# Reductions on the unnormalized row, one scaling pass instead of two, and all first-matmul evacuations on ScalarE, in a recurrent layer with an int8 product

**Profile.** The page is one execution under the profiler, slowest core; times in us unless marked ns, Lnnn a source line. Parts: engine busy times, 40 slices in busy tenths (PEclk is TensorE's granted clock), DMA queues, the critical chain, the costliest instruction groups (busy, mean ns, idle before and its releaser), DMA issues.

```text
span 2771.9 us, 32539 instructions; the slowest of 8 cores (2752.8 to 2771.9 us)
## 1 busy us (share of the span) xinstructions
PE 1936.5 (70%) x11392; PEld 1207.0 (44%) x11392; DVE 1028.2 (37%) x2090; ACT 1010.1 (36%) x1605; POOL 456.2 (16%) x200
## 2 busy tenths in 40 slices
PE   0358777777787777777877777777777777787761
PEld 0135444444454444444444444444444444454430
DVE  1223333444433334444333344443333444433332
ACT  2122333444333333443333344433333344433333
POOL 0001122111111221111112211201122111111220
PEclk9999888888888888888888888889888888898985
DMA  5200011111100111111000000000000000000000
GB/s 144 79 20 2 15 31 31 31 31 31 31 19 13 31 31 31 31 31 31 23 9 31 31 31 31 31 31 31 1 31 31 31 31 31 31 31 1 31 16 31
DMA packets 23376, 83.88 MB, mean 30 GB/s; under 512 B 3248, under 2 KB 3248, under 8 KB 23216
## 3 DMA queue, kind: packets, MB, share of 16 engines
q1 hardware_dynamic: 14336, 47.72, 5.5%
q0 software_dynamic: 8880, 34.08, 4.2%
HBM read 48.24 MB, written 33.56 MB: 30 GB/s over the span
## 4 chain that ended last, share of the span: by engine, by line
PE 39%; ACT 20%; DVE 19%; issue 15%; POOL 3%; DMA 3%; DVEq 1%; ACTq 0%; SPq 0%; POOLq 0%
PE psm L393 24%; PE psm L429 8%; ACT big L586 3%; DVE big L590 3%; DVE big L593 3%; POOL Ab L446 3%; ACT big L612 3%; ACT big L625 3%; DVE stats L616 3%; DVE big L547 3%; ACT big L606 2%; DVE big L533 2%; ACT big L528 2%; PE pstx L350 2%; PE pstq L369 2%
## 5 line engine op out<-in xcount | busy, mean ns | idle before, releaser
L515 PE MATMUL psm<-big,wbh 128*128 128x256 bf16 x4096 | 586.0, 297 | 307.1 <-DVE big L533 221.0
L515 PEld LDWEIGHTS psm<-big,wbh 128*128 128x128 bf16 x4096 | 426.1, 106 | 420.8 <-issue 334.5
L393 PE MATMUL psm<-wch,big 128*128 128x512 bf16 x2048 | 497.7, 387 | 0.4 <-POOL big L560 0.3
L438 ACT ACTIVATE Ab<-psm,zcol,stats 128x512 f32<-128x512 f32 x128 | 99.3, 776 | 591.8 <-PE psm L429 587.6
L515 PE MATMUL psm<-big,wbl 128*128 128x256 bf16 x2048 | 313.3, 304 | 0.0
L393 PEld LDWEIGHTS psm<-wch,big 128*128 128x128 bf16 x2048 | 204.0, 100 | 244.4 <-issue 17.5
L446 POOL TENSOR_TENSOR Ab<-Ab,csbc 128x1024 f32<-128x1024 f32 x64 | 150.3, 2349 | 726.0 <-ACT Ab L438 726.0
L409 DVE SCALAR_TENSOR_TENSOR big<-psm,big 128x512 f32<-128x512 f32 x128 | 88.6, 692 | 478.5 <-PE psm L393 475.2
L429 PE MATMUL psm<-qrs,big 128*128 128x512 bf16 x1024 | 244.2, 382 | 6.0 <-ACT Ab L438 5.2
L515 PEld LDWEIGHTS psm<-big,wbl 128*128 128x128 bf16 x2048 | 224.5, 110 | 49.1
L393 PE MATMUL psm<-wcl,big 128*128 128x512 bf16 x1024 | 242.3, 379 | 0.0
(11 more groups left out here) (73 smaller groups left out, 1835.0 us busy)
## 6 DMA issues: line engine op xcount, KB each, us to landing
big<-x SPq DMA_DIRECT2D x32, 1024.0 KB, 8.2
y<-big POOLq DMA_DIRECT2D x32, 1024.0 KB, 5.3
big<-wbT SPq DMA_DIRECT2D x1, 4096.0 KB, 24.4
big<-wcT SPq DMA_DIRECT2D x1, 4096.0 KB, 16.8
big<-rhs SPq DMA_DIRECT2D x1, 4096.0 KB, 15.1
gbc<-gamma SPq DMA_DIRECT2D x1, 512.0 KB, 7.0
bbc<-beta SPq DMA_DIRECT2D x1, 512.0 KB, 9.7
ccbc<-bc SPq DMA_DIRECT2D x1, 512.0 KB, 12.6
```

The source lines that it names most:

```text
L393: e.matmul(psm2[b][:, 0:512], hh[pp][:, kk * CT + ii * 128: kk * CT + (ii + 1) * 128], ww[:, kk * D + nn * 512: kk * D + (nn + 1) * 512], ...
L438: e.activation(Ab[:, ii * D + nn * 512: ii * D + (nn + 1) * 512], psm3[:, 0:512], AF.Identity, bias=zcol[:], scale=s),
L515: st=(idx == 0), sp=(idx == nmm - 1): e.matmul(psm1[b][:, 0:CT], w[:, kk * D + jj * 128: kk * D + (jj + 1) * 128], xx[pp][:, kk * CT:(kk + ...
```

**Starting point.**

| what | value |
|---|---|
| time, median of 2 runs | 2837.56 us (2815.97 to 2859.14) |
| time of the profiled execution | 2773.45 us |
| span of the slowest core in it (core 1) | 2771.9 us (all cores: 2752.8 to 2771.9) |
| TensorE matmuls busy | 1936.5 us, 70% |
| VectorE busy | 1028.2 us, 37%, 2090 instructions |
| ScalarE busy | 1010.1 us, 36%, 1605 instructions |
| GpSimd busy | 456.2 us, 16% |
| chain that ended last | PE 39%, ACT 20%, DVE 19%, issue 15%, POOL 3%, DMA 3% |
| mean granted TensorE clock, core 1 | 0.868 |

**Task.**

```python
# layer part 1, per batch entry (T=8192, D=1024)
lam = sigmoid(log_lambda_raw)
x_b = x @ Wb.T + bb
h_all = linear_recurrence(lam, (1.0 - lam) * x_b)     # over time
z = h_all @ Wc.T + bc + x
z = (z - mean(z)) / sqrt(var(z) + 1e-5) * gamma + beta
x = layernorm(x + z)                                  # the second normalization
# layer part 2, int8 product with a scale for each row
lhs_scale = max(max|x| over the row, 1e-12) / 127
q_lhs = clip(round(x / lhs_scale), -127, 127)
acc = q_lhs @ q_rhs                                   # q_rhs, rhs_scale by column
x = layernorm(x + acc * lhs_scale * rhs_scale)        # the third normalization
```

**Modification.** In the quantization of a row, the maximum and the minimum of the unnormalized row in A are reduced, and the largest magnitude of the normalized row is worked out from them with column-sized operations. One ScalarE pass then writes the normalized and scaled row from A to B, and A keeps the unnormalized row. The residual of the third normalization is therefore formed from A, with the row's scale and bias, in two VectorE passes in place of one. All eight evacuations of the first product are done by ScalarE; before, the odd ones were VectorE's. Five names are added to the table of statistics columns.

```diff
@@ -446,11 +447,16 @@
             P.step("gpsimd", lambda e, ii=i: e.tensor_tensor(
                 Ab[:, ii * D:(ii + 1) * D], Ab[:, ii * D:(ii + 1) * D],
                 csbc[:], OP.mult), reads=["Ab", "csbc"], writes=["Ab"])
-            P.step("vector", lambda e, ii=i, pp=p, acc=sc("sr2", i, 1):
+            P.step("vector", lambda e, ii=i, pp=p, s2=sc("rs2", i, 1):
                    e.scalar_tensor_tensor(
-                Ab[:, ii * D:(ii + 1) * D], Ab[:, ii * D:(ii + 1) * D], 1.0,
-                B_[pp][:, ii * D:(ii + 1) * D], OP.mult, OP.add, accum_out=acc),
-                reads=["Ab", f"B{p}"], writes=["Ab", f"stats{p}"])
+                Ab[:, ii * D:(ii + 1) * D], A_[pp][:, ii * D:(ii + 1) * D], s2,
+                Ab[:, ii * D:(ii + 1) * D], OP.mult, OP.add),
+                reads=["Ab", f"A{p}", f"stats{p}"], writes=["Ab"])
+            P.step("vector", lambda e, ii=i, pp=p, b2=sc("nm2", i, 1),
+                   acc=sc("sr2", i, 1): e.tensor_scalar(
+                Ab[:, ii * D:(ii + 1) * D], Ab[:, ii * D:(ii + 1) * D],
+                b2, None, OP.add, OP.add, accum_out=acc),
+                reads=["Ab", f"stats{p}"], writes=["Ab", f"stats{p}"])
 
         def ln_stats_steps(p, sumk, sqk, vak, rsk, nmk, i=None):
             stk = f"stats{p}"
@@ -524,16 +530,10 @@
         def v_evac(c, j):
             p = c & 1
             bk = j % 2
-            if j % 2 == 0:
-                P.step("scalar", lambda e, jj=j, b=bk, pp=p: e.activation(
-                    vh[pp][:, jj * CT:(jj + 1) * CT], psm1[b][:, 0:CT], AF.Identity,
-                    bias=omlbb[:, jj:jj + 1], scale=omlc[:, jj:jj + 1]),
-                    reads=[f"psm1{bk}", "omlbb", "omlc"], writes=[f"vh{p}"])
-            else:
-                P.step("vector", lambda e, jj=j, b=bk, pp=p: e.tensor_scalar(
-                    vh[pp][:, jj * CT:(jj + 1) * CT], psm1[b][:, 0:CT],
-                    omlc[:, jj:jj + 1], omlbb[:, jj:jj + 1], OP.mult, OP.add),
-                    reads=[f"psm1{bk}", "omlbb", "omlc"], writes=[f"vh{p}"])
+            P.step("scalar", lambda e, jj=j, b=bk, pp=p: e.activation(
+                vh[pp][:, jj * CT:(jj + 1) * CT], psm1[b][:, 0:CT], AF.Identity,
+                bias=omlbb[:, jj:jj + 1], scale=omlc[:, jj:jj + 1]),
+                reads=[f"psm1{bk}", "omlbb", "omlc"], writes=[f"vh{p}"])
 
         def scan_j(c, j):
             p = c & 1
@@ -603,31 +603,51 @@
             Ak, Bk, qk = f"A{p}", f"B{p}", f"q{p}"
             stk = f"stats{p}"
             sc = sc_of(p)
+            P.step("vector", lambda e, ii=i, pp=p, o=sc("mx", i, 1): e.tensor_reduce(
+                o, A_[pp][:, ii * D:(ii + 1) * D], AX.X, OP.max),
+                reads=[Ak], writes=[stk])
+            P.step("vector", lambda e, ii=i, pp=p, o=sc("mn", i, 1): e.tensor_reduce(
+                o, A_[pp][:, ii * D:(ii + 1) * D], AX.X, OP.min),
+                reads=[Ak], writes=[stk])
             P.step("scalar", lambda e, ii=i, pp=p, acc=sc("srq", i, 1): e.activation(
                 B_[pp][:, ii * D:(ii + 1) * D], A_[pp][:, ii * D:(ii + 1) * D],
                 AF.Square, accum_out=acc),
                 reads=[Ak], writes=[Bk, stk])
             ln_stats_steps(p, "sr1", "srq", "va2", "rs2", "nm2", i)
-            P.step("scalar", lambda e, ii=i, pp=p, b=sc("nm2", i, 1),
-                   s=sc("rs2", i, 1): e.activation(
-                B_[pp][:, ii * D:(ii + 1) * D], A_[pp][:, ii * D:(ii + 1) * D],
-                AF.Identity, bias=b, scale=s),
-                reads=[Ak, stk], writes=[Bk])
-            P.step("vector", lambda e, ii=i, pp=p, o=sc("am", i, 1): e.tensor_reduce(
-                o, B_[pp][:, ii * D:(ii + 1) * D], AX.X, OP.max,
-                apply_absolute_value=True), reads=[Bk], writes=[stk])
+            P.step("vector", lambda e, o=sc("mu2", i, 1), a=sc("sr1", i, 1):
+                   e.tensor_scalar(o, a, 1.0 / D, None, OP.mult),
+                   reads=[stk], writes=[stk])
+            P.step("vector", lambda e, o=sc("mx", i, 1), a=sc("mx", i, 1),
+                   b=sc("mu2", i, 1): e.tensor_tensor(o, a, b, OP.subtract),
+                   reads=[stk], writes=[stk])
+            P.step("vector", lambda e, o=sc("mn", i, 1), a=sc("mu2", i, 1),
+                   b=sc("mn", i, 1): e.tensor_tensor(o, a, b, OP.subtract),
+                   reads=[stk], writes=[stk])
+            P.step("vector", lambda e, o=sc("am", i, 1), a=sc("mx", i, 1),
+                   b=sc("mn", i, 1): e.tensor_tensor(o, a, b, OP.max),
+                   reads=[stk], writes=[stk])
+            P.step("vector", lambda e, o=sc("am", i, 1), a=sc("am", i, 1),
+                   b=sc("rs2", i, 1): e.tensor_tensor(o, a, b, OP.mult),
+                   reads=[stk], writes=[stk])
             P.step("vector", lambda e, o=sc("sro", i, 1), a=sc("am", i, 1): e.tensor_scalar(
                 o, a, 1e-12, i127[:], OP.max, OP.mult),
                 reads=[stk, "i127"], writes=[stk])
             P.step("vector", lambda e, o=sc("ivs", i, 1), a=sc("sro", i, 1): e.reciprocal(o, a),
                    reads=[stk], writes=[stk])
+            P.step("vector", lambda e, o=sc("srs", i, 1), a=sc("rs2", i, 1),
+                   b=sc("ivs", i, 1): e.tensor_tensor(o, a, b, OP.mult),
+                   reads=[stk], writes=[stk])
+            P.step("vector", lambda e, o=sc("nb2", i, 1), a=sc("nm2", i, 1),
+                   b=sc("ivs", i, 1): e.tensor_tensor(o, a, b, OP.mult),
+                   reads=[stk], writes=[stk])
             sl = slice(i * D, (i + 1) * D)
-            P.step("scalar", lambda e, s=sl, pp=p, sv=sc("ivs", i, 1): e.activation(
-                A_[pp][:, s], B_[pp][:, s], AF.Identity, bias=zcol[:], scale=sv),
-                reads=[Bk, stk, "zcol"], writes=[Ak])
+            P.step("scalar", lambda e, s=sl, pp=p, sv=sc("srs", i, 1),
+                   bb_=sc("nb2", i, 1): e.activation(
+                B_[pp][:, s], A_[pp][:, s], AF.Identity, bias=bb_, scale=sv),
+                reads=[Ak, stk], writes=[Bk])
             P.step("vector", lambda e, s=sl, pp=p: e.tensor_scalar(
-                q_[pp][:, s], A_[pp][:, s], cxc[:], cxc[:], OP.add, OP.subtract),
-                reads=[Ak, "cxc"], writes=[qk])
+                q_[pp][:, s], B_[pp][:, s], cxc[:], cxc[:], OP.add, OP.subtract),
+                reads=[Bk, "cxc"], writes=[qk])
 
         for k in range(NCH + 2):
             if k == 0:
```

More of the change, by code:

```diff
@@ L177, in build_nc @@
                       ("sr2", NTT), ("sr2q", NTT), ("va3", NTT), ("rs3", NTT),
-                      ("nm3", NTT)]:
+                      ("nm3", NTT), ("mx", NTT), ("mn", NTT), ("srs", NTT),
+                      ("nb2", NTT), ("mu2", NTT)]:
             SC[nm] = (ofs, w)
             ofs += w
-        assert ofs <= 64
+        assert ofs <= 64, ofs
         big1 = sbt("big1", [128, 8192])
```

**Forecast.** A serial chain between VectorE and ScalarE, not TensorE, was taken to set the time where the change acts. Quantization +5.3, evacuations −1.7 and residual +1.3 gave +4.9 us a chunk, times 32 +157 us: 2995 us, range 2935 to 3045.

**After the run.** Run time went up by 5.4%.

The changed kernel took 2922.16 us (median of 12 runs, 2916.42 to 2989.71); the kernel before, timed beside it, took 2774.14 us (median of 10 runs, 2770.99 to 2880.95). The ratio is 1.054, with a 95% interval from 1.051 to 1.057: about 150 us, or 5.4%, slower. In some executions of every kernel here the cores of one die, or of both, show a lower granted clock and run longer, and the ratios leave out executions in which this lengthened the time by more than some 1%. The two executions of before that were known ahead of the prediction (2859.14 and 2815.97 us) lie well above its later median.

A forecast was written before the change was run, and what follows sets the result against it.

The forecast's parts named there:

- direction: Whole kernel: slower by over 2% at a chance of 0.88, within 2% at 0.08, faster by over 2% at 0.04.
- sum: Whole change: +4.9 us a chunk, times 32, +157 us in all.
- 2.66 us for two reductions: Each quantization pass: the Square must wait for both new reductions, 1.33 us each with the gap, +2.66 us.
- 0.9 for the place behind the scan: Each quantization pass: reductions stand behind the scan the Square ran beside, and the Square follows with a hand-over, +0.9 us.
- Seven column operations: Each quantization pass: seven more column-sized operations at 0.26 us each, +1.8 us.
- What was saved: Each quantization pass: one ScalarE pass with its hand-over, 1.41 us, and the old reduction, 1.33, gone, −2.7 us.
- the sum said 2.6: Quantization terms together: net +2.6 us a pass, +5.3 us a chunk.
- The residual: Back part: the sum at L450 becomes two passes, the chunk's last on the path ahead of L574, +1.3 us a chunk.
- The evacuations: At L533: moving odd evacuations to ScalarE takes 0.54 us with its gap off the chain three times, −1.7 us a chunk.
- The way to the other side: Behind L533: if PE sets the end, reductions hide, saving 1 to 2 us a chunk, some 2790 us; not believed.

**Why the prediction was right in its direction and its sum, and missed the time.**

**The main cause.** The changed kernel was 148 us slower because its new quantization lengthens the chain of waits by more than the moved evacuations shorten it. The quantization sits in a chain that goes back and forth between VectorE and ScalarE, and the change puts two full-row VectorE reductions in front of the ScalarE Square, which has to wait for them. Taking the two reductions out of the changed kernel shortened each quantization pass by 3.5 us, 7.0 us for a chunk of 256 rows, and the span of its cores, where the granted clock was not lowered, from 2911.1 to 2682.3 us by the median, below the 2758.6 us of the kernel before. That part was forecast: 2.66 us for two reductions and 0.9 for the place behind the scan, together 3.56.

**How much of it is the wait.** The prediction said that the Square waits because the reductions write the statistics key that it also writes. With the reductions under a key of their own, and no instruction changed, the span was 91.4 us shorter (2914.9 to 2823.5) and the two quantization passes of a chunk 1.49 and 1.40 us. So about 2.9 of the 7.0 us a chunk come from the false order. The other 4.1 are what the reductions cost even with the Square beside them, since VectorE works through both before the first statistics operation.

**Seven column operations.** Forecast +1.8 us a pass, by steps of 0.26 us. Seven such operations added alone to the kernel before cost 1.86 and 1.82 us in the two passes of a chunk, 120 us of span. Their busy time of 0.16 us would have given three fifths of that. The forecast had read its 0.26 us from a column operation to the ScalarE pass behind it; between two dependent column operations the added ones show 0.264 us, so the one could stand for the other. The Trainium skill, VectorE: DVE Perf Modes, section on the errata of SBUF-source operations, says that these operations pay a fixed cost for each instruction, and gives (N+151)/0.96 ns for an fp32 tensor_tensor of N elements, checked there for 512 and 2048. Worked out with it, an estimate: 158 ns for one element and 1224 for 1024. The trace agrees, with 159 and 1225 ns; the further 0.10 us between dependent ones is in neither figure and is measured here.

**What was saved.** One ScalarE pass and one reduction, forecast at −2.7 us a pass. No run took them out by themselves; the new quantization alone, with the residual and the evacuations as before, cost 2.60 and 2.57 us a pass, where the sum said 2.6. It made the kernel 1.068 times as long.

**The residual.** Forecast +1.3 us a chunk; with the two-pass residual alone the stretch between the int8 product and the first normalization of a chunk grew by 1.40 us, in the whole change by 1.50. The term had the length of the old pass, 1.23 us, but the new ones take 1.28 each, with a gap of 0.13 between them.

**The evacuations.** For the move of the odd evacuations from VectorE to ScalarE the prediction took off 1.7 us a chunk, 0.54 us "with its gap" three times. The move alone brought −2.52 us in the two quantization passes of a chunk and a kernel of 2703 us (ratio 0.975). Both factors were too small: all four odd evacuations of a chunk stood on the chain of waits, and one cost it 0.64 us, from its start (1451.06) to that of the scan behind it (1451.70), of which 0.54 us is only the busy part. Four times 0.64 is 2.56. On ScalarE the evacuation runs beside VectorE's rounding. The 0.8 us by which this term was too small is more than the difference between the forecast 4.9 and the measured 4.24 us a chunk; the residual's 0.1 to 0.2 us too little went the other way.

**The sum and the time.** The prediction added 157 us; measured were 148 us between the medians, 150 by the ratio and 143.0 between the profiled spans. Those 143 are 31 chunks at 4.27 us, 132.4 (from the first to the last copy of a scanned chunk, 219.4 to 2656.3 us before and 219.4 to 2788.6 after), and 10.6 behind the last copy, where quantizations and residuals are still to be done and no evacuations are left to gain from. But the predicted 2995 us, with a range from 2935 to 3045, was above the measured 2922.16. The step that failed is the starting point: 2995 is the sum on top of 2837.56 us, the median of two executions 43 us apart, while the profiled execution of the same kernel, from which every row was read, took 2773.45 us. Ten executions of that kernel now have their median at 2774.14 us, so 63 of the 73 us by which the forecast missed lie in the starting point. From the profiled execution the same sum gives 2930 us, and a range as wide around it would have held the measured time. The rest is the sum's own: too high by some 20 us over the 31 chunks, by the evacuations, and too low by 6 us in the end, where it had one chunk's 4.9 us.

**The way to the other side.** The prediction named the TensorE groups that stood idle behind the odd evacuations: if TensorE set the end, the reductions would hide. It did not. The two odd evacuations of a chunk beside the first normalization did leave 4.0 and 2.8 us earlier (5.15 and 5.17 us behind the start of its ScalarE pass before, 1.15 and 2.33 after), but the two behind the roundings left 1.0 us later, held up by the longer quantization. TensorE's idle time ahead of the first product's matmuls went up from 307.1 to 363.8 us, 359.1 of them now behind the ScalarE evacuation, and the stretch that TensorE does bound, from the copy of the scanned chunk through the second and the int8 product, stayed at 35.0 us a chunk.

**What to carry to other kernels.**

Where two engines hand a row back and forth, add up the steps of the chain, not the bytes or the passes: here one full pass less on ScalarE was paid for with one full pass more on VectorE and seven column operations, and a column operation costs a fifth of a full pass. Before an operation is put in front of a hand-over, look at what key or semaphore it shares with the other engine's next operation. Add a forecast change to the execution whose profile was read, and put a change that has several parts on the chip one part at a time: its best part here, hidden in a slower whole, made the kernel 2.5% faster.

**What the runs showed of the hardware that was not expected.**

- Where the Square was freed, the column statistics still waited for the second reduction: VectorE takes its queue in order, so the freed Square saved 1.4 to 1.5 us a pass and not the 3.5 us that leaving the reductions out did.
- A transfer on the chain of waits need not cost anything. Chain of waits of the change without its reductions, core 3:

```profile
1502.92 0.10 DVE big L597
1503.09 8.67 DMA big<-x
```

  The transfer of x can only start when L597 has read the old x. DMA is 6% of the chain in this kernel, against 3% in the kernel before, and it looks like the next limit. The timeline of the same place says otherwise:

```profile
1511.89 1.09 PE L351 MATMUL pstx<-idf,big 128*128 128x128 f32 x4 [6.77 <-DMA big<-x]
1513.11 1.90 ACT L558 CAST big<-big 128x2048 bf16<-128x2048 f32 x1 [2.07 <-DVE big L547]
1514.92 0.58 ACT L356 CAST big<-pstx 128x512 bf16<-128x512 f32 x1
```

  TensorE transposes x as soon as it is there, but ScalarE takes the result (L356) only behind the copy of the scanned chunk (L558), which stands ahead of it in its queue. From that copy to the second product it was 6.62 us on the mean and 6.74 at most on this core, 6.68 in the kernel before. On core 0 of the same execution the transposition came 3.3 us or more ahead of the copy, and the transfer isn't among the longest parts of its chain, where it is 4.1% of core 3's. What an earlier transfer would bring wasn't tried, but nothing here shows a loss to it.
- The mean granted clock fell from 0.868 to 0.845, and cost nothing where TensorE sets the time. From the first matmul of the second product to the last evacuation of the int8 product, TensorE was busy throughout at a mean granted clock of 0.985 before and 0.986 after, and took 28.32 and 28.06 us. It fell in the two quantization halves, from 0.81 to 0.76, where TensorE was busy 61% of the time before and 57% after. Where it was low in the first stretch it did cost time: at 0.80 that stretch took 34.5 us, at 1.00 it took 27.9 (core 3 of the change without its reductions).
